# Single-column reciprocal root with per-partition scalars, and a new table for the opening of a convolution-attention kernel

## What was changed

`group_scale` takes its mean, variance and reciprocal root on single columns with `tensor_scalar`, whose second operand is a per-partition scalar (one value for each partition) where it was a second tensor. The new `rsqrt_column` makes a Newton step in two linked operations, where `rsqrt` takes three, and carries a known factor that is multiplied out at the end. `scale_scores` has one linked operation fewer. In the table of the opening chunk 9's pooling goes from slot 2 to 4, the turn of chunk 8, the third `t_block` and its norms from 5 to 4, the second scores from 6 to 4, the softmax from 13 to 12, two Gram steps one slot later, and the squares of chunks 9 to 15 one to three slots later.

```diff
@@ -70,12 +70,12 @@
                   stats={23: 2}, group=1, split_gram=3, t={6: 0, 9: 1, 10: 2}, norms={7: 0, 10: 1, 11: 2},
                   scores={10: 0, 11: 1, 12: 2}, logits=15, softmax=17, proj=19,
                   value=21, splits={})
-    first = Plan(slots=19, pools={0: 8, 2: 9, 6: 10, 7: 11, 9: 12, 10: 13, 11: 14, 13: 15}, shift=3,
-                  squares={2: 8, 6: 9, 7: 10, 8: 11, 10: 12, 11: 13, 14: 14, 15: 15},
-                  turns={5: 8, 7: 9, 8: 10, 9: 11, 11: 12, 12: 13, 15: 14, 16: 15},
-                  grams={7: 8, 8: 9, 9: 10, 10: 11, 13: 12, 15: 13, 17: 14, 18: 15},
-                  stats={}, group=0, split_gram=0, t={1: 0, 2: 1, 5: 2}, norms={1: 0, 2: 1, 5: 2},
-                  scores={3: 0, 6: 1, 7: 2}, logits=8, softmax=13, proj=14,
+    first = Plan(slots=19, pools={0: 8, 4: 9, 6: 10, 7: 11, 9: 12, 10: 13, 11: 14, 13: 15}, shift=3,
+                  squares={2: 8, 7: 9, 9: 10, 11: 11, 12: 12, 14: 13, 15: 14, 16: 15},
+                  turns={4: 8, 7: 9, 8: 10, 9: 11, 11: 12, 12: 13, 15: 14, 16: 15},
+                  grams={7: 8, 8: 9, 9: 10, 10: 11, 14: 12, 16: 13, 17: 14, 18: 15},
+                  stats={}, group=0, split_gram=0, t={1: 0, 2: 1, 4: 2}, norms={1: 0, 2: 1, 4: 2},
+                  scores={3: 0, 4: 1, 7: 2}, logits=8, softmax=12, proj=14,
                   value=16, splits={14: 0, 15: 1})
 
     with ExitStack() as ctx:
@@ -144,10 +144,9 @@
         negmean = cols(2)
         newton_a = cols(6)
         all_squares, all_sums, mean2, var = [newton_a[:, 2 + n:3 + n] for n in range(4)]
-        gmv = newton_a[:, 2:4]
+        gmv, root = newton_a[:, 2:4], newton_a[:, 1:2]
         w_sums = cols(12)
         eff_bias = cols(6)
-        n_eff_bias = cols(6)
         norm_b = cols(6)
         key_cols = norm2 = cols(6)
         rnorm = cols(6)
@@ -878,6 +877,18 @@
                     link(nc.vector.scalar_tensor_tensor(out=y, in0=a, scalar=1.5, in1=y,
                                                         op0=ALU.add, op1=ALU.mult))
 
+            def rsqrt_column(y, v):
+
+                a = newton_a[:, 0:1]
+                link(nc.vector.tensor_scalar(a.bitcast(I32), v.bitcast(I32), 1, None, ALU.logical_shift_right))
+                link(nc.vector.tensor_scalar(y.bitcast(I32), a.bitcast(I32), -1.0, RSQRT_MAGIC, ALU.mult, ALU.add))
+                factor = 1.0
+                for _ in range(3):
+                    link(nc.vector.tensor_scalar(a, y, v, y, ALU.mult, ALU.mult))
+                    link(nc.vector.tensor_scalar(y, a, -3.0 * factor ** 2, y, ALU.add, ALU.mult))
+                    factor = -2.0 * factor ** 3
+                return 1.0 / factor
+
             def split_lo(s, j):
 
                 dve.wait_ge(hi_ready, NCH * s.b + j + 1)
@@ -971,15 +982,15 @@
 
                 dve.wait_ge(group_done, s.b + 1)
                 link(nc.vector.tensor_copy(gmv, bank_c[:, 0:2]))
-                link(nc.vector.tensor_tensor(mean2, gmv[:, 0:1], gmv[:, 0:1], ALU.mult))
-                link(nc.vector.scalar_tensor_tensor(out=var, in0=gmv[:, 1:2], scalar=GN_EPS, in1=mean2,
-                                                    op0=ALU.add, op1=ALU.subtract))
-                rsqrt(rstd, var)
-                nc.vector.tensor_scalar(rstd_g, rstd, 1.0 / POOL ** 4, None, ALU.mult)
-                nc.vector.tensor_scalar(half_rstd, rstd, 0.5 / POOL ** 4, None, ALU.mult)
-                link(nc.vector.tensor_tensor(negmean[:, s.parity:s.parity + 1],
-                                             neg_shift[:, s.parity:s.parity + 1], gmv[:, 0:1], ALU.subtract))
-                nc.vector.tensor_tensor(delta, gmv[:, 0:1], rstd, ALU.mult).then_inc(mean_ready, 1)
+                link(nc.vector.tensor_scalar(mean2, gmv[:, 0:1], gmv[:, 0:1], None, ALU.mult))
+                link(nc.vector.tensor_scalar(var, gmv[:, 1:2], GN_EPS, mean2, ALU.add, ALU.subtract))
+                scale = rsqrt_column(root, var)
+                nc.vector.tensor_scalar(rstd_g, root, scale / POOL ** 4, None, ALU.mult)
+                nc.vector.tensor_scalar(half_rstd, root, 0.5 * scale / POOL ** 4, None, ALU.mult)
+                nc.vector.tensor_scalar(negmean[:, s.parity:s.parity + 1], neg_shift[:, s.parity:s.parity + 1],
+                                        gmv[:, 0:1], None, ALU.subtract)
+                link(nc.vector.tensor_scalar(rstd, root, scale, None, ALU.mult))
+                nc.vector.tensor_scalar(delta, gmv[:, 0:1], rstd, None, ALU.mult).then_inc(mean_ready, 1)
 
             def gram_low(s):
                 nc.vector.tensor_scalar(sums3, channel_sums, rstd, 1.0 / POOL ** 2, ALU.mult, ALU.mult).then_inc(sums_ready, 1)
@@ -1027,17 +1038,17 @@
                 dve.wait_ge(s_read, NT * (s.b + 1))
                 w_s, w_delta = w_sums[:, 0:2 * NT], w_sums[:, 2 * NT:4 * NT]
                 link(nc.vector.tensor_tensor(eff_bias, kq_bias_flat, w_delta, ALU.subtract))
-                link(nc.vector.tensor_scalar(n_eff_bias, eff_bias, float(NPOS), None, ALU.mult))
-
-                link(nc.vector.scalar_tensor_tensor(out=norm_b, in0=w_s, scalar=2.0, in1=n_eff_bias,
+                link(nc.vector.scalar_tensor_tensor(out=norm_b, in0=eff_bias, scalar=0.5 * NPOS, in1=w_s,
                                                     op0=ALU.mult, op1=ALU.add))
-                link(nc.vector.tensor_tensor(norm_b, norm_b, eff_bias, ALU.mult))
+                link(nc.vector.scalar_tensor_tensor(out=norm_b, in0=norm_b, scalar=2.0, in1=eff_bias,
+                                                    op0=ALU.mult, op1=ALU.mult))
                 link(nc.vector.tensor_tensor(norm_b, norm_b, norm2, ALU.add))
                 link(nc.vector.tensor_scalar(norm_b, norm_b, NORM_EPS * NORM_EPS, None, ALU.max))
                 rsqrt(rnorm, norm_b)
                 nc.vector.tensor_tensor(key_cols[:, 0:NT], rnorm[:, 0:NT], eff_bias[:, 0:NT], ALU.mult)
                 link(nc.vector.tensor_tensor(key_cols[:, NT:2 * NT], rnorm[:, 0:NT], w_s[:, 0:NT], ALU.mult))
-                nc.vector.tensor_tensor(sum_q, w_s[:, NT:2 * NT], n_eff_bias[:, NT:2 * NT], ALU.add)
+                nc.vector.scalar_tensor_tensor(out=sum_q, in0=eff_bias[:, NT:2 * NT], scalar=float(NPOS),
+                                               in1=w_s[:, NT:2 * NT], op0=ALU.mult, op1=ALU.add)
                 nc.vector.tensor_tensor(rq_temp, rnorm[:, NT:2 * NT], temp, ALU.mult)
                 nc.vector.tensor_tensor(st, st, rnorm[:, 0:NT].unsqueeze(2).to_broadcast([P, NT, P]), ALU.mult)\
                     .then_inc(s_scaled, 1)
```

## The program it belongs to

```python
# x: (16, 384, 64, 64) f32
x_n = group_norm(x, G=32, eps=1e-5)
x_  = x_n.reshape(B, C, 32, 2, 32, 2).mean(axis=(3, 5))      # 2x2 pooling
q, k = split(conv1x1(x_, qk_w, qk_b))                         # 12 heads of 32 channels
q, k = q / max(norm(q), 1e-12), k / max(norm(k), 1e-12)       # norm over the 1024 positions
attn = softmax(einsum('bhdn,bhen->bhde', q, k) * temperature) # 32 x 32 for each head
v    = conv1x1(x_n, v_w, v_b)
y    = x + conv1x1(einsum('bhde,bhen->bhdn', attn, v), proj_w, proj_b)
```

## Where the time went without the edit

| what | value |
|---|---|
| time, median of 3 runs (lowest, highest) | 1346.32 us (1345.2, 1347.02) |
| profiled execution: its own time, span | 1346.73 us, 1344.3 us |
| TensorE matmul busy (PE) | 1309.8 us, 97% |
| VectorE busy (DVE) | 978.6 us, 73% |
| ScalarE busy (ACT) | 873.9 us, 65% |
| GpSimd busy (POOL), all in the opening | 12.7 us, 1% |
| PE busy from 0 to 20, 20 to 40, 40 to 60, 60 to 80, 80 to 100 us | 9.57, 12.57, 16.51, 12.63, 18.81 us |
| PE busy from 200 to 600 us | 400.00 us of 400 |
| granted TensorE clock in those five stretches, and from 200 to 600 us | 1.00, 0.84, 0.90, 0.70, 0.96; 1.00 |

### Its profile

One profiled execution on the slowest core, in us unless ns is written; L12 is line 12 of the kernel. 1 busy time (PEld: TensorE's weight loads), 2 busy tenths in 40 slices (PEclk: granted clock), 3 DMA queues, 4 the chain that ended last, 5 costly groups with the idle time before them and its releaser, 6 DMA issues.

```text
span 1344.3 us, 21155 instructions
## 1 busy us (share of the span) xinstructions
PE 1309.8 (97%) x7275; PEld 1138.6 (85%) x7275; DVE 978.6 (73%) x2994; ACT 873.9 (65%) x1385; POOL 12.7 (1%) x24
## 2 busy tenths in 40 slices
PE   5789999999999999999999999999999999999999
PEld 4678888888888888888888888888888888888887
DVE  7887878776877767878676877767878776875632
ACT  6555775757667576775757667576775757666454
POOL 1100000000000000000000000000000000000000
PEclk9879999999999999999999999999999999999999
DMA  9324553544545444553544545444553544542223
GB/s 341 92 84 142 172 168 132 164 165 141 180 149 166 148 143 157 172 171 129 163 166 142 180 149 175 133 150 154 173 171 128 164 164 141 181 149 95 79 102 126
DMA packets 109721, 205.06 MB, mean 153 GB/s; under 512 B 10032, under 2 KB 11184, under 8 KB 109616
## 3 DMA queue, kind: packets, MB, share of 16 engines
q1 hardware_dynamic: 109616, 203.73, 46.6%
HBM read 103.03 MB, written 100.66 MB: 152 GB/s over the span
## 4 chain that ended last, share of the span: by engine, by line
PE 94%; DVE 4%; ACT 1%; issue 1%; DMA 0%; DVEq 0%; ACTq 0%
PE main L415 20%; PE main L417 19%; PE main L416 19%; PE bank_f L544 3%; PE bank_f L468 3%; PE gram_a L482 2%; PE bank_c L415 2%; PE bank_c L417 2%; PE bank_d L415 2%; PE bank_d L417 2%; PE bank_d L416 2%; PE bank_c L416 2%; PE bank_d L544 2%; PE gram_b L490 1%; PE gram_b L416 1%; PE gram_b L417 1%
## 5 line engine op out<-in xcount | busy, mean ns | idle before, releaser
L695 ACT ACTIVATE staged<-main,small 128x512 f32<-128x512 f32 x384 | 263.2, 687 | 370.9 <-PE main L417 351.4
L415 PE MATMUL main<-x_hi,m_hi 128*128 128x512 f32 x1152 | 470.5, 408 | 1.2 <-DVE m_lo L1099 1.2
L417 PE MATMUL main<-x_hi,m_lo 128*128 128x512 f32 x1152 | 451.1, 392 | 0.0
L416 PE MATMUL main<-x_lo,m_hi 128*128 128x512 f32 x1152 | 450.4, 391 | 0.0
L884 DVE SCALAR_TENSOR_TENSOR x_lo<-xs,small,x_hi 128x1536 fp32r<-128x1536 f32 x128 | 232.6, 1817 | 166.1 <-ACT x_hi L686 164.8
L417 PEld LDWEIGHTS main<-x_hi,m_lo 128*128 128x128 f32 x1152 | 216.2, 188 | 47.9
L415 PEld LDWEIGHTS main<-x_hi,m_hi 128*128 128x128 f32 x1152 | 217.1, 188 | 40.0 <-DVE m_lo L1099 1.4
L416 PEld LDWEIGHTS main<-x_lo,m_hi 128*128 128x128 f32 x1152 | 217.4, 189 | 38.3
L707 ACT ACTIVATE squares<-xs,small 128x1536 bf16<-128x1536 f32 x128 | 200.8, 1569 | 0.0
L686 ACT ACTIVATE x_hi<-xs,small 128x1536 fp32r<-128x1536 f32 x128 | 200.8, 1569 | 0.0
L903 DVE SCALAR_TENSOR_TENSOR halves<-xs,small 128x768 f32<-128x768 f32 x112 | 113.3, 1012 | 11.0 <-DMA xs<-x 10.6
(11 more groups left out here) (211 smaller groups left out, 2052.5 us busy)
## 6 DMA issues: line engine op xcount, KB each, us to landing
xs<-x SPq DMA_DIRECT2D x128, 768.0 KB, 5.4
y<-staged SPq DMA_DIRECT2D x384, 256.0 KB, 3.1
xs<-L_conv_qk_w SPq DMA_DIRECT2D x1, 1152.0 KB, 14.1
xs<-L_conv_v_w SPq DMA_DIRECT2D x1, 576.0 KB, 14.9
xs<-L_conv_proj_w SPq DMA_DIRECT2D x1, 576.0 KB, 10.8
small<-L_conv_temperature SPq DMA_DIRECT2D x4, 0.4 KB, 9.5
small<-L_conv_qk_b SPq DMA_DIRECT2D x2, 1.5 KB, 7.6
small<-L_conv_v_b SPq DMA_DIRECT2D x1, 1.5 KB, 5.7
```

The costliest lines, as they stand in the source:

```text
L415: nc.tensor.matmul(dst, lhs[0], rhs[0], start=start, stop=False, skip_group_check=skip)
L416: nc.tensor.matmul(dst, lhs[0], rhs[1], start=False, stop=False, skip_group_check=skip)
L417: return nc.tensor.matmul(dst, lhs[1], rhs[0], start=False, stop=stop, skip_group_check=skip)
L695: nc.scalar.activation(staged[:, u % STAGES, :], main_bank[u % 3][:, :], ACT.Identity, bias=bias[:, NT * s.parity + o:NT * s.parity + o + ...
```

## Timing with the edit

Run time stayed within half a per cent, down by 0.23%.

The kernel after takes 1343.10 us (median of 20 executions, 1342.5 to 1344.79), the kernel before 1346.99 us beside it (20 executions, 1345.14 to 1347.72). The ratio is 0.9977, with a 95% interval of 0.9970 to 0.9983: faster by 0.17 to 0.30%. The times of either kernel lie in two groups some 1.7 us apart: before 4 executions up to 1345.43 us and 16 from 1346.15 us on, after 13 up to 1343.32 us and 7 from 1344.14 us on. The profiled execution after took 1342.68 us, with a span of 1340.6 us (1344.3 before, of an execution of 1346.73 us).

The account below looks back on a forecast made before the run. TensorE, busy without a gap from about 100 us, was taken as the bound, so only the opening could pay. 2.4 + 1.2 + 0.2 = 3.8 us off 1346.32 gave 1342.5 us, range 1340.4 to 1344.4.

Parts of the forecast that it names:

- That only the opening can pay: Until image 0's first product TensorE waits, so savings there reach the end; shorter VectorE links in steady images are worth nothing.
- That two-tensor operations on single columns are held up by GpSimd, and one-tensor ones are not: Opening's group statistics: four operations of 0.72 and 0.65 us beside GpSimd would take 0.16 as one-tensor operations, about 2.0 us off.
- That three links fewer bring another 0.6 us: Opening's group statistics: three links fewer at 0.2 us each give 0.6 us; 2.4 of 2.6 us taken with the operand change.
- That the earlier score read brings 1.2 us: Opening: VectorE's score reads no longer stand behind a chunk's pooling, so the third read starts about 1.2 us sooner than 56.29.
- That the moved pooling gives part of it back: Opening: the next turn waits for the moved pooling ahead of the third score block, so some gain returns; no separate size.
- That the norm chain's link brings 0.2 us, and the moved squares, softmax and Gram steps nothing: Opening: the norm chain's link gives 0.2 us; squares, softmax and grams moved later keep the same chain neighbours, so give nothing.
- The other side: Scalars as dear as second tensors beside GpSimd and moved pooling delaying third score block: about 1 us longer, 1347.3 us.

## Looking back

### Why the prediction was right, and where a step of it failed

The prediction was 1342.5 us, with a range of 1340.4 to 1344.4 us: 3.8 us off 1346.32 us. Measured were 1343.10 us against 1346.99 us, 3.9 us by the medians and 3.1 us (2.3 to 4.0) by the ratio. The profiles show 3.70 us less, all of it ahead of the first product of image 0.

**The main cause of the gain has two parts: 1.93 us come from VectorE no longer being held up by GpSimd in the opening's group statistics, and 1.43 us from TensorE's clock no longer falling after a wait of 2.33 us.** The norm chain's link adds 0.19 us, and 0.15 us arise later. That the sum of 3.8 us came so near to 3.70 is partly luck: the prediction had the statistics 0.5 us too high, and a term of 1.2 us for an earlier start that by itself gives nothing, where the clock, which it did not count, gave 1.43.

- *That only the opening can pay.* Right. TensorE is busy for 400.00 us of the 400 between 200 and 600 us in both kernels; the first product starts at 87.11 us in place of 90.81, and the span is shorter by just that.
- *That two-tensor operations on single columns are held up by GpSimd, and one-tensor ones are not.* Right, and shown: with GpSimd's subtractions begun after the statistics, and nothing else changed, the operations that had taken 0.72 and 0.65 us took 0.16, and the chain from the first copy to the last operation fell from 5.16 to 3.02 us. I had 2.0 us for it; it is 2.14, as a fifth such operation took 0.27 in place of 0.16 us, which I had not counted. All five end 0.01 or 0.02 us behind the end of one of GpSimd's subtractions of 0.73 us. The Trainium skill says on its page SBUF — State Buffer (section "SBUF: two separate sides") that VectorE and GpSimd share one pair of ports, which the one that starts first holds for its whole instruction, and that a VectorE operation with two SBUF inputs, or in a mode that uses both ports, needs it. By that rule the two-tensor operations wait for the end of the subtraction, and the one-tensor ones pass unless they run in such a mode. The trace agrees for single columns: 0.65 us against 0.21 us beside the same 4.14 us of GpSimd.
- *That three links fewer bring another 0.6 us.* This step failed. It counted every link at the 0.2 us of an operation without a per-partition scalar. With one such scalar an operation takes 0.21 in place of 0.16 us, with two 0.27, so a Newton step of two links takes 0.56 us (three steps from 29.88 to 31.55 us) where three undisturbed links take 0.58 (30.16 to 30.74 us in the kernel whose GpSimd begins later). From its first copy to its last operation the undisturbed old chain needs 3.02 us and the new one 3.18. So the links bring nothing, and the statistics as a whole 1.93 us where I took 2.4. The Trainium skill's page VectorE: DVE Perf Modes (section "Rules for kernel authors") advises to keep down the count of chained operations; here fewer operations were no quicker, as each carried more scalars.
- *That the earlier score read brings 1.2 us.* This is the step whose mechanism failed. The size was near (beyond the 1.93 us of the statistics VectorE reads the third score block 1.43 us sooner), but the way of it was wrong. TensorE's second score block starts 1.68 us sooner beyond the 1.93, but then the turn of the next chunk waits 1.62 us for the moved pooling. What pays is the clock. Before, TensorE stood for 2.33 us ahead of the second block, and from this block to the third reads it ran at a granted clock of 0.74 on average, between its levels of 2.4 and 1.2 GHz: the same 44 products took 6.67 us, and 5.09 us where the clock was 1.00. With the old table kept, and nine useless products put into that wait, the kernel before took 1345.15 us (1345.22 with the new table alone), and the one with the new statistics 1342.85 us (1343.10 for the whole change). From the first high Gram part, which follows the statistics, to the third reads the time fell from 22.13 to 20.56 us by these products alone: the clock is worth 1.57 us. The prediction had named the clock as something that may come on top; it is the whole of this term.
- *That the moved pooling gives part of it back.* Right, and in the whole change it gives back all that the earlier start wins: with the clock high in both, the third reads come 20.56 us after the first high Gram part in the old order and 20.70 in the new, 0.14 us later, which leaves 1.43 of the 1.57 us. With the old statistics they came after 20.28 us in the new order, so there 0.28 us of the earlier start was left.
- *That the norm chain's link brings 0.2 us, and the moved squares, softmax and Gram steps nothing.* The first is right: the third reads come 3.36 us sooner and the scaled scores 3.55, which is 0.19 us between the two. For the second, one entry of the table (the pooling of chunk 9) brought 1344.92 us alone, against 1345.22 us with the whole table. Some 0.15 us more arise between the scaled scores and the first product (29.95 us before, 29.80 after). Of the ten traces six have a mean granted clock of 0.72 from 62 to 86 us and take 29.95 or 29.96 us there; four have 0.79 and take 29.48 to 29.80 us. Kernels with the old table and the old norm chain are in both groups, so the 0.15 us goes with the clock of the traced execution; that the change gives it is not shown.
- *The other side* (a per-partition scalar as dear beside GpSimd as a second tensor) did not come: 0.21 and 0.27 us, both beside GpSimd and in the next image without it.

What stays open: the whole change has 7 of 20 executions at 1344.14 us and more, and the new table alone 3 of 10 at 1346.15 us and more, while the new statistics with nine useless products had none of 10 there (at most 1343.13 us). The clock may have fallen elsewhere in those, for instance after the new wait of 1.62 us, which both have, but none of them was traced. And the fall behind the wait of 2.33 us was itself seen in one trace; that it is the usual case in the kernel before rests on the times with the wait filled.

### What to carry to other kernels

Look for equal small operations of one line that take several times as long in one stretch as in another, and see which engine works just then; here a change of the operands' form was worth 1.93 us, and the number of operations nothing. A wait of TensorE costs more than its length where the clock falls behind it: before an order is changed to shorten such a wait, put useless products into it; if that alone gives the gain, the order was not the point. When two parts of a change, each alone, add up to more than the whole in their profiles (3.22 + 1.79 against 3.70 us), look for what both remove or for what differs from execution to execution. Here it was the latter: the clock happened to stay high in the profiled execution with the new statistics alone, and the medians (2.53 + 1.57 against 3.89 us) show little excess.

### What the runs showed that was not expected

- Whether TensorE's clock falls after a wait of 2.1 to 2.3 us differs between traces of this stretch: it was 0.74 on average behind 2.33 us (kernel before) and 1.00 behind 2.22 us (new statistics alone) and 2.06 us (GpSimd later). This probably also makes the two groups of the kernel before: 16 of 20 took 1346.15 us or more and 4 at most 1345.43 us, and with nine products in the wait all ten took 1344.76 to 1345.44 us. It is not shown by a trace, as no execution of its faster group was profiled, and the mean granted clock of a whole execution does not tell the groups apart: of the 19 beside the kernels with nine products, the four faster ones and twelve of the slower ones all have 0.991.
- A per-partition scalar costs time of its own on a single column: 0.15 or 0.16 us without, 0.21 with one, 0.27 with two.
- Not every one-tensor operation passes GpSimd: on 128x3 with a per-partition scalar one took 1.09 us beside GpSimd in the kernel after and 0.22 us in the next image, on 128x384 0.73 and 0.42 us. The 128x1 ones were never held up. The kernel before has the same 0.73 and 1.09 us in this place. The rows, of the kernel after, beside GpSimd and later without it:

```profile
41.58 0.73 DVE L938 TENSOR_SCALAR pooled<-pooled,small 128x384 f32<-128x384 f32 x1
42.23 1.09 DVE L940 TENSOR_SCALAR small<-small 128x3 f32<-128x3 f32 x1
```

```profile
94.98 0.42 DVE L938 TENSOR_SCALAR pooled<-pooled,small 128x384 f32<-128x384 f32 x1
95.31 0.22 DVE L940 TENSOR_SCALAR small<-small 128x3 f32<-128x3 f32 x1
```
